# Where three layer norms are normalized: from ScalarE and GpSimd to VectorE

### What is the reference?

```python
def _layernorm(x, axis=-1, eps=1e-05):
    m = jnp.mean(x, axis=axis, keepdims=True)
    v = jnp.var(x, axis=axis, keepdims=True)
    return (x - m) / jnp.sqrt(v + eps)

# attention, called with the first layer norm of x as target
qkv = target @ w_qkv
scores = jnp.einsum('bhqd,bhkd->bhqk', q, k) * (1.0 / np.sqrt(HD))
scores = scores * causal - (1.0 - causal) * NEG
out = jnp.einsum('bhqk,bhkd->bhqd', jax.nn.softmax(scores, axis=-1), v)
y = out @ w_proj + b_proj + target
attn = (y - mu) * jax.lax.rsqrt(var + EPS) * ln_gamma + ln_beta      # second norm
x = x + attn

# experts, called with the third layer norm of x as tensor
probs = jax.nn.softmax(tensor @ Wr + br)
topv, topi = jax.lax.top_k(probs, 2)
h = jax.nn.relu(jnp.einsum('bsd,edh->bseh', tensor, W1) + b1)
y = jnp.einsum('bseh,ehm->bsem', h, W2) + b2
x = x + gated sum of y over the two chosen experts
```

### What was edited?

Before, GpSimd made four small products per norm (variance plus epsilon, the power -0.5, mean times rstd, its negative), ScalarE normalized four tiles with scale and bias, and for the second norm GpSimd (in the last batch VectorE) multiplied by gamma and added the residual. After, VectorE adds epsilon, GpSimd takes the power alone, and VectorE normalizes: the first and the third norm in one pass per tile, (x - mean) * rstd, the second in two, (z - mean) * gamma and then times rstd plus the residual. The first of those two does not wait for the power.

```diff
-    (2, 2): [("LN2N0", -1)],
-    (2, 3): [("LN2N1", -1), ("X1A", -1)],
+    (2, 3): [("X1A", -1)],
     (2, 4): [("LN1N0", 2), ("LN1N1", 2), ("X1B", -1)],
...
# GpSimd
-                        pool.wait_ge(s_mv[j], held(pool, n + 1))
-                        pool.wait_ge(s_norm[j], held(pool, n))
-                        pool.tensor_scalar(veps[:, j, :], mv[:, j, :, 1], EPS, None, ALU.add).then_inc(s_coef[j], 1)
-                        pool.wait_ge(s_coef[j], held(pool, 4 * n + 1))
+                        pool.wait_ge(s_mv[j], held(pool, 2 * n + 2))
+                        pool.wait_ge(s_x1 if j == 1 else s_norm[j], held(pool, 2 * n if j == 1 else n))
                         pool.tensor_tensor(rstd[:, j, :], veps[:, j, :], neg_half[:, :], ALU.pow).then_inc(s_coef[j], 1)
-                        pool.wait_ge(s_coef[j], held(pool, 4 * n + 2))
-                        pool.tensor_tensor(nmr0[:, j, :], mv[:, j, :, 0], rstd[:, j, :], ALU.mult).then_inc(s_coef[j], 1)
-                        pool.wait_ge(s_coef[j], held(pool, 4 * n + 3))
-                        pool.tensor_scalar(nmr[:, j, :], nmr0[:, j, :], -1.0, None, ALU.mult).then_inc(s_coef[j], 1)
...
-                    elif name == "X1A":
-                        pool.tensor_tensor(z[:, :, :], z[:, :, :], gammab[:, None, :].to_broadcast([P, NT, D]), ALU.mult).then_inc(s_x1, 1)
-                    elif name == "X1B":
-                        pool.tensor_tensor(x1w[:, :, :], z[:, :, :], xr[:, :, :], ALU.add).then_inc(s_x1, 1)
...
# ScalarE
-                for i in range(2 * half, 2 * half + 2):
-                    last = act.activation(dst[:, i, :], src[:, i, :], ACT.Identity, bias=nmr[:, j, i:i + 1], scale=rstd[:, j, i:i + 1])
...
# VectorE
+                        dve.wait_ge(s_mv[j], held(dve, 2 * n + 1))
+                        dve.tensor_scalar(veps[:, j, :], mv[:, j, :, 1], EPS, None, ALU.add).then_inc(s_mv[j], 1)
...
+                    elif name in ("LN1N0", "LN1N1", "LN3N0", "LN3N1"):
+                        dve.wait_ge(s_coef[j], n + 1)
+                        for i in range(2 * half, 2 * half + 2):
+                            last = dve.tensor_scalar(dst[:, i, 0:D], src[:, i, :], mv[:, j, i, 0:1], rstd[:, j, i:i + 1], ALU.subtract, ALU.mult)
...
+                    elif name == "X1A":
+                        dve.wait_ge(s_mv[1], 2 * n + 1)
+                        for i in range(NT):
+                            last = dve.scalar_tensor_tensor(out=z[:, i, :], in0=z[:, i, :], scalar=mv[:, 1, i, 0:1], in1=gammab[:, :],
+                                                            op0=ALU.subtract, op1=ALU.mult)
...
+                    elif name == "X1B":
+                        dve.wait_ge(s_coef[1], n + 1)
...
+                        for i in range(NT):
+                            last = dve.scalar_tensor_tensor(out=x1w[:, i, :], in0=z[:, i, :], scalar=rstd[:, 1, i:i + 1], in1=xr[:, i, :],
+                                                            op0=ALU.mult, op1=ALU.add)
```

More of the change, by code:

```diff
@@ L192, in moe_block @@
         rstd = sb("rstd", [P, 3, NT])
-        nmr0 = sb("nmr0", [P, 3, NT])
-        nmr = sb("nmr", [P, 3, NT])
         rows = [[sb(f"rows{i}{c}", [P, NT, RW]) for c in range(2)] for i in range(2)]
@@ L280, in moe_block @@
         s_coef = [sem(f"ln{k}_coef") for k in range(3)]
-        s_norm = [sem(f"ln{k}_normed") for k in range(3)]
+        s_norm = {j: sem(f"ln{j}_normed") for j in (0, 2)}
         s_xout = sem("xn_stored")
@@ L602, in do @@
                         n, j = b + k, int(name[2]) - 1
-                        pool.wait_ge(s_mv[j], held(pool, n + 1))
-                        pool.wait_ge(s_norm[j], held(pool, n))
-                        pool.tensor_scalar(veps[:, j, :], mv[:, j, :, 1], EPS, None, ALU.add).then_inc(s_coef[j], 1)
-                        pool.wait_ge(s_coef[j], held(pool, 4 * n + 1))
+                        pool.wait_ge(s_mv[j], held(pool, 2 * n + 2))
+                        pool.wait_ge(s_x1 if j == 1 else s_norm[j], held(pool, 2 * n if j == 1 else n))
                         pool.tensor_tensor(rstd[:, j, :], veps[:, j, :], neg_half[:, :], ALU.pow).then_inc(s_coef[j], 1)
-                        pool.wait_ge(s_coef[j], held(pool, 4 * n + 2))
-                        pool.tensor_tensor(nmr0[:, j, :], mv[:, j, :, 0], rstd[:, j, :], ALU.mult).then_inc(s_coef[j], 1)
-                        pool.wait_ge(s_coef[j], held(pool, 4 * n + 3))
-                        pool.tensor_scalar(nmr[:, j, :], nmr0[:, j, :], -1.0, None, ALU.mult).then_inc(s_coef[j], 1)
                         if j == 0 and isinstance(n, int) and n == 0:
-                            pool.wait_ge(s_coef[j], 4)
+                            pool.wait_ge(s_coef[j], 1)
                             for q in range(2):
@@ L623, in do @@
                         pool.tensor_tensor(xr[:, :, :], xr[:, :, :], betab[:, None, :].to_broadcast([P, NT, D]), ALU.add).then_inc(s_xb, 1)
-                    elif name in ("X1A", "X1B") and isinstance(b, int) and b + k == B - 1:
-                        pass
-                    elif name == "X1A":
-                        n = b + k
-                        pool.wait_ge(s_norm[1], held(pool, n + 1))
-                        pool.tensor_tensor(z[:, :, :], z[:, :, :], gammab[:, None, :].to_broadcast([P, NT, D]), ALU.mult).then_inc(s_x1, 1)
-                    elif name == "X1B":
[L631 to L635, removed]
-                        pool.tensor_tensor(x1w[:, :, :], z[:, :, :], xr[:, :, :], ALU.add).then_inc(s_x1, 1)
                     elif name.startswith("SCATTER"):
@@ L679, in _ @@
             ones_rows(0)
-            def norm(j, n, dst, src, half):
-                act.wait_ge(s_coef[j], 4 * n + 4)
-                for i in range(2 * half, 2 * half + 2):
-                    last = act.activation(dst[:, i, :], src[:, i, :], ACT.Identity, bias=nmr[:, j, i:i + 1], scale=rstd[:, j, i:i + 1])
-                if half:
-                    last.then_inc(s_norm[j], 1)
             def step(b, pb, has):
@@ L732, in do @@
                         act.copy(va[q][:, :, :, 0:HD], pM[:, :].rearrange("p (i h d) -> p i h d", i=NT, h=H)).then_inc(s_v, 1)
[L733 to L743, removed]
                     elif name == "COPY":
@@ L1048, in prepare @@
                 dve.tensor_copy(w1s[:, :, HID:HID + HC], pM[:, 0:E * HC].rearrange("p (e c) -> p e c", e=E)).then_inc(s_b1, 1)
-                zero_k(0)
             def step(b, pb, has):
@@ L1102, in do @@
                         last.then_inc(s_stat[j], 1)
-                        dve.wait_ge(s_coef[j], held(dve, 4 * n))
+                        dve.wait_ge(s_x1 if j == 1 else s_norm[j], held(dve, 2 * n if j == 1 else n))
                         dve.wait_ge(s_stat[j], held(dve, n + 1))
@@ L1114, in do @@
                         dve.tensor_tensor(z[:, :, :], pM[:, :].rearrange("p (i d) -> p i d", i=NT), xnr[:, :, :], ALU.add).then_inc(s_z, 1)
[L1115 to L1118, removed]
+                    elif name in ("LN1N0", "LN1N1", "LN3N0", "LN3N1"):
+                        j, half = int(name[2]) - 1, int(name[4])
+                        if j == 0:
+                            src, dst = xin[(pb + k) % 2], xn
+                            dve.wait_ge(s_xt, due(n))
+                            dve.wait_ge(s_xout, due(16 * n))
+                        else:
+                            q = (pb + 1) % 2
+                            src, dst = x1w, rows[q][0]
+                            if isinstance(n, int):
+                                dve.wait_ge(s_sc[q], due(64 * (n - q)))
+                        dve.wait_ge(s_coef[j], n + 1)
+                        for i in range(2 * half, 2 * half + 2):
+                            last = dve.tensor_scalar(dst[:, i, 0:D], src[:, i, :], mv[:, j, i, 0:1], rstd[:, j, i:i + 1], ALU.subtract, ALU.mult)
+                        if half:
+                            last.then_inc(s_norm[j], 1)
+                            if j == 0 and isinstance(n, int) and n == 0:
+                                zero_k(0)
+                    elif name == "X1A":
[3 more added lines that the diff above has]
+                                                            op0=ALU.subtract, op1=ALU.mult)
+                        last.then_inc(s_x1, 1)
+                    elif name == "X1B":
+                        dve.wait_ge(s_coef[1], n + 1)
@@ L1119, in do @@
                         dve.wait_ge(s_x1, 2 * n + 1)
                         dve.wait_ge(s_xb, 2 * n + 2)
-                        dve.wait_ge(s_norm[2], n)
-                        dve.wait_ge(s_x1d, 16 * n)
-                        dve.tensor_tensor(x1w[:, :, :], z[:, :, :], xr[:, :, :], ALU.add).then_inc(s_x1, 1)
+                        dve.wait_ge(s_norm[2], due(n))
+                        dve.wait_ge(s_x1d, due(16 * n))
+                        for i in range(NT):
```

(2 more changed lines are left out.)

### Where does the old version spend its time?

The page is one execution under the profiler, slowest core; times in us unless marked ns, Lnnn a source line. Parts: engine busy times, 40 slices in busy tenths (PEclk is TensorE's granted clock), DMA queues, the critical chain, the costliest instruction groups (busy, mean ns, idle before and its releaser), DMA issues.

```text
span 666.4 us, 17040 instructions
## 1 busy us (share of the span) xinstructions
PE 519.3 (78%) x4293; PEld 342.8 (51%) x4326; DVE 448.7 (67%) x1402; ACT 379.7 (57%) x915; POOL 366.1 (55%) x577
## 2 busy tenths in 40 slices
PE   2168999998798798898797997511599999999930
PEld 0034445454454354354353552211589999989930
DVE  4357767878679579678577783436267777767726
ACT  4316776876776676777676767420255555555520
POOL 7113444754875875865765848574144545454544
PEclk9999999999999899999899998755599999999985
DMA  2434334243243243343376402732222222222228
GB/s 78 107 98 115 102 106 120 89 117 103 87 127 98 82 125 95 105 118 84 100 219 164 128 3 66 246 133 80 50 56 66 59 60 67 59 60 60 60 90 288
DMA packets 61937, 67.79 MB, mean 102 GB/s; under 512 B 8402, under 2 KB 52245, under 8 KB 59456
## 3 DMA queue, kind: packets, MB, share of 16 engines
q1 hardware_dynamic: 56128, 58.22, 31.5%
q0 software_dynamic: 4608, 8.47, 4.0%
q10 hardware_dynamic: 1152, 0.53, 0.3%
HBM read 44.63 MB, written 21.12 MB: 99 GB/s over the span
## 4 chain that ended last, share of the span: by engine, by line
PE 41%; issue 15%; DVE 13%; DMA 13%; POOL 11%; ACT 4%; SPq 1%; POOLq 1%; DVEq 1%; ACTq 0%
DMA result_rows<-yg,ydest 9%; PE pO L843 8%; PE pU L873 7%; PE pS L859 6%; PE pU L991 4%; PE pS L1001 4%; PE pM L831 3%; PE pU L877 3%; POOL pr L595 3%; POOL routed_rows L642 2%; PE pM L921 2%; POOL rstd L607 2%; ACT yg L789 1%; DMA ks<-k_parts 1%; PE pM L946 1%
## 5 line engine op out<-in xcount | busy, mean ns | idle before, releaser
L699 ACT ACTIVATE pr<-pS 128x512 f32<-128x512 f32 (+1 forms) x352 | 188.3, 559 | 81.1 <-PE pS L859 73.4
L873 PE MATMUL pU<-ks,qs 96*128 96x512 bf16 (+3 forms) x512 | 115.9, 307 | 24.2 <-DMA ks<-k_parts 17.5
L655 POOL DMA_INDIRECT result_rows<-yg,ydest x80 | 79.2, 990 | 96.0 <-ACT yg L789 81.1
L843 PE MATMUL pO<-pr,va 128*9 128x512 f32 (+3 forms) x1024 | 94.6, 442 | 26.2 <-POOL pr L595 21.7
L595 POOL TENSOR_SCALAR_AFFINE_SELECT pr<-pr 128x512 f32<-128x512 f32 x128 | 81.2, 638 | 58.5 <-ACT pr L699 56.6
L1062 DVE TENSOR_REDUCE nmax<-pU 128x2 f32<-128x1024 f32 x64 | 78.4, 1225 | 50.1 <-PE pU L877 48.0
L859 PE MATMUL pS<-qs,ks 128*128 128x256 bf16 (+3 forms) x480 | 107.5, 298 | 5.1 <-ACT pr L699 4.2
L642 POOL DMA_INDIRECT routed_rows<-rows,dest x64 | 65.6, 1025 | 53.6 <-DVE res_row L1180 33.8
L1001 PE MATMUL pS<-qs,xnT 128*128 x640 | 87.2, 280 | 0.2 <-issue 0.2
L873 PEld LDWEIGHTS pU<-ks,qs 96*128 96x128 bf16 x512 | 45.5, 99 | 80.5 <-issue 29.9
L877 PE MATMUL pU<-maskneg,identb 128*128 128x256 bf16 (+1 forms) x320 | 82.1, 257 | 0.0
(11 more groups left out here) (168 smaller groups left out, 852.4 us busy)
## 6 DMA issues: line engine op xcount, KB each, us to landing
ks<-k_parts SPq DMA_DIRECT2D x48, 192.0 KB
qs<-q_parts SPq DMA_DIRECT2D x16, 384.0 KB
xg<-routed_rows SPq DMA_DIRECT2D x80, 65.0 KB, 1.9
w1s<-L_ffn_W SPq DMA_DIRECT2D x4, 1024.0 KB, 6.5
ks<-result_rows SPq DMA_DIRECT2D x8, 512.0 KB, 6.7
q_parts<-parts SPq DMA_DIRECT2D x16, 192.0 KB
k_parts<-parts SPq DMA_DIRECT2D x16, 192.0 KB, 2.7
qs<-q_parts SPq DMA_DIRECT2D x16, 192.0 KB
```

What stands on the lines that cost most here:

```text
L655: pool.indirect_dma_start(results[:, :], bass.IndirectOffsetOnAxis(ap=ydest[q][:, 0:1], axis=0), yg[q % 2][:, :], None, bounds_check=2 * B ...
L699: act.activation(prob_of[kb][:, h:h + nh, :], pS[:, (g + i) % 2, 0:nh * QN[kb]].rearrange("p (h q) -> p h q", h=nh), ACT.Exp, scale=SCALE) ...
L843: last = pe.matmul(pO[32 * h:32 * h + HD + 1, kb * P:T], va[pvp][:, kb, G * gm + h, :], prob_of[kb][:, h, :], start=(kb == 0), stop=(kb == ...
L873: pe.matmul(dst, qs[0:MROW, p1, h, qt * P:(qt + 1) * P], ks[0:MROW, p1, h, 0:(qt + 1) * P], start=start, stop=False, skip_group_check=True)
```

### What were the times without the change?

| | us |
|---|---|
| median of 3 runs (lowest to highest) | 672.2 (668.4 to 674.61) |
| time of the profiled execution | 668.21 |
| its span on the core | 666.4 |
| TensorE matmul busy | 519.3 (78%) |
| VectorE busy | 448.7 (67%) |
| ScalarE busy | 379.7 (57%) |
| GpSimd busy | 366.1 (55%) |

### What did the forecast say?

TensorE's order of work sets the attention's pace, visibly waiting for GpSimd's masking. Gains of 11 us (waits) and 3.5 us (drain), less 2.5 us (bursts), net 12 us off 672.2: 660 us, 648 to 671 in eight of ten cases.

### What happened to the run time?

The edit saved 1.1% of the run time.

The kernel after takes 663.29 us (median of 4 runs, 662.12 to 666.38), the kernel before beside it 672.56 us (4 runs, 668.4 to 674.61). The ratio is 0.9889, with a 95% interval of 0.9844 to 0.9934: 4 to 10 us faster. The profiled execution took 664.13 us, its span is 662.4 us.

The account below looks back on a forecast made before the run.

Parts of the forecast that it names:

- Half of the 3.1 us: Attention: half of TensorE's 3.1 us wait per batch for GpSimd's masking comes back over some seven overlapping batches, 11 us.
- close to 48 us: Attention phase: time of one batch, read from 240 us holding five, with TensorE's order of work setting the pace.
- VectorE's sixteen passes: Each batch: sixteen 128x128 passes on VectorE at 0.28 us each, 4.5 us, most of it taken by holes.
- The bursts: VectorE: up to eight passes together, 2.2 us, hold up maxima that TensorE's next scores need; cost some 2.5 us.
- The drain, 3.5 us: After the loop: second norm's chain shrinks from 436.98-442.09 us to about 3 us, third saves some 1.5; 3.5 us together.
- The strongest way to the other side, 689 us: TensorE waits for all 4.5 us of VectorE's passes in seven batches; masking returns 11 us, drain 3.5; 17 us slower.

### Why the prediction's total came out and its steps did not

The main cause of the measured gain is that the small steps around the power left GpSimd's queue. In the kernel before, two sets of them, with their powers eight operations of 128x4, stand with two scatters ahead of a mask (GpSimd's masking of the probabilities) that TensorE waits for, 7.8 us in one row. With the second norm alone changed the kernel took 653.2 us, against 671.5 us for the kernel before beside it; with that norm's three extra small steps put back on GpSimd, 670.0 us. Over four batches those steps lengthened TensorE's wait for the mask from 11.1 to 17.6 us. In some batches TensorE's clock also falls to 1.2 GHz at this wait: in two profiles of the kernel before, the same four batches took 197.4 us at a granted clock of 0.98 and 204.5 us at 0.93. So part of the gain is a shorter wait and part is the clock, in shares that differ from one execution to the next. The main loss is the first norm's move to VectorE: without it the change takes 652.3 us, with it 663.3 us.

- **"Half of the 3.1 us" that TensorE waits for the mask in a batch comes back, 11 us in all, chiefly by 2.55 us of gamma product and residual sum off GpSimd.** This step failed. Moving these two alone to VectorE took 673.0 us, against 673.0 us for the kernel before: both stand behind the awaited mask in GpSimd's queue. The small steps, which the prediction named and did not price, stand ahead of it. Nor did TensorE's waiting shrink in the whole change: over four batches it had 25.8 and 22.4 us without work in the two profiles before and 26.9 us after, as waits for VectorE took the place of 10 us of waits for the mask. What came back is the clock: 0.98 and 0.93 in that stretch before, 1.00 after, with 171.6 and 182.1 us of matmul time before and 169.0 us after. The batch itself, read as close to 48 us, was 49.4 us (197.4 / 4).
- **VectorE's sixteen passes, "if each costs what a statistics pass of that size does", take 4.5 us a batch.** The passes were mis-sized. VectorE's busy time rose by 6.6 us a batch (from 148.3 to 174.6 us in four): a pass takes 0.34 us alone and up to 0.82 us beside GpSimd's masks and scatters, and some 1 us a batch are additions of epsilon (3.96 us in four batches), which the sum left out.
- **"The bursts" of passes on VectorE "cost some 2.5 us", as they hold up maxima.** Far too little for the first norm, and too much for the third: with the second and third norm changed the kernel took 652.3 us, with the second alone 653.2 us. With the first changed too, the kernel stood 6.8 us later at batch 1 (160.02 against 153.22 us) and took 5.3 us more for the next four batches (195.91 against 190.59 us). The first norm's four passes stand where TensorE's transposes, or the start of the whole kernel, wait for them.
- **The start was not in the sum at all.** The first row maximum of the attention comes at 42.5 us where it came at 38.9 us, because VectorE's first four passes stall beside GpSimd's zeroing of the query buffer. Putting them first in VectorE's queue changed nothing (663.6 us): they then took 7.18 us beside a zeroing of 7.10 us.
- **"The drain, 3.5 us".** Near in sum: 2.9 us up to the last scatter (from 31.7 to 28.8 us after the last projection's sum), and 3.2 us up to the experts' first transpose (from 38.2 to 35.0 us). The time from that scatter to that transpose varies from 6.2 to 8.1 us over all profiles. The parts came out otherwise: the second norm gave 2.7 us, where about 2 was forecast, the third 0.25 us instead of 1.5 us, because its power waited behind scatters on GpSimd.
- **The strongest way to the other side, 689 us,** saw VectorE's passes as the danger, and the first norm's are. But what they cost was paid for by shorter waits for the mask and by the clock; the clock the prediction left out on both sides.

So 660 us stood near 663.3 us by luck, because two errors met: a gain of 18 us from the second norm, larger than thought and for another reason, and a loss of 11 us by the first norm that was hardly seen. Not settled are some 3 us between the experts' first transpose and the end (193.4 us before, 189.9 us after), for two kernels without any gain, the one with gamma product and residual sum alone moved and the one with the small steps put back, have 190.9 and 191.4 us there.

### What carries over to other kernels?

Before an operation is credited with a wait, find its place in the queue of the engine that is waited for: what stands ahead of the awaited result counts, and there even operations of 0.2 us add up, as each has its gap. Where a wait comes with a lower clock, the clock's row belongs in the sum: here a batch took 51.1 us in a profile of the kernel before where the clock fell at a wait of 2.5 us, and 47.4 us with the second norm alone changed, where that wait was at most 1.5 us and the clock stayed at 1.00; 2.8 of these 3.7 us are matmul time. And a change made of several moves should be tried move by move; here one of the three norms gave nearly all of the gain, one was free, and one took more than half of the gain back.

### What did the runs show of the hardware?

- VectorE's passes with scalars per partition (128x128, f32) take 1.1 us for four in a row, and up to 2.43 us for four in a row while GpSimd masks or scatters (223.76 us in the kernel after); beside GpSimd's zeroing four took 7.18 us. Statistics passes (0.27 to 0.30 us) and maxima (1.21 to 1.23 us for the longest) keep their time throughout.
- A chain of four operations of 128x4 on GpSimd takes 2.2 us (212.00 to 214.19 us), of which the power is 1.05 us and the rest small operations and their gaps.
- A wait of similar length did not always bring the clock down: with the small steps put back, one wait of 3.21 us (to 222.32 us) was followed by a clock of 1.00, while in the second profile of the kernel before a wait of 2.51 us (to 223.37 us) came with some 7 us at 1.2 GHz. What tips the clock stays open.
